# Recursive-least-squares attention plus an expert layer: factors transposed between the expert pairs

### Which function is being tuned?

```python
xn = _layernorm(x, axis=-1)
# attention branch: Q, K, V of 128 columns, and per batch a scan over the 2048 tokens
def step(carry, qkv):
    A, M = carry                       # A starts as the identity, M as zero
    q, k, v = qkv
    s_t = jnp.sum(k * q, axis=-1, keepdims=True)
    u = k / (jnp.linalg.norm(k, axis=-1, keepdims=True) + EPS)
    Au = jnp.einsum('bij,bj->bi', A, u)
    denom = 1.0 + jnp.sum(u * Au, axis=-1, keepdims=True)
    A = A - jnp.einsum('bi,bj->bij', Au, Au) / denom[..., None]
    z = Au / denom
    alpha = s_t * z
    M = M + jnp.einsum('bi,bj->bij', v, alpha)
    o = jnp.einsum('bij,bj->bi', M, q)
    return ((A, M), o)
attn = O @ Wo.T + bo
# expert branch: 8 experts of 256 x 256, the 2 best of each token, gates renormalised
gate = jax.nn.softmax(xn @ Wg + bg, axis=-1)
topk_vals, topk_idx = jax.lax.top_k(gate, 2)
y = jnp.einsum('bsi,eoi->bseo', xn, We) + be
out = x + attn + jnp.einsum('bseo,bse->bso', y, gate_sparse)
```

### What does the change do?

- The 33 transposes of a round go to TensorE in three parts (10, 11 and 11 columns of the factor, the reciprocals with the first), after the pairs 23, 24 and 25 of the 36; VectorE alone evicts them, and stages the first two chunks.
- In the panel loop ScalarE stages the factor and VectorE forms `LT`; GpSimd has no part in it. In the output loop ScalarE stages the factor instead of GpSimd.
- The second round uses `YTs` and `YT` again instead of its own pair, and GpSimd writes the identity into `YT` at the start of both rounds.
- v is loaded in the second round, one chunk with each of the pairs 10 to 25, into columns 0 to 127 of `GR`, which are not read any more; the buffer `vin` and the loads in the output loop are gone.

```diff
...
+    Y_PARTS = ((0, 10), (10, 21), (21, 32))
+    Y_AFTER = 23
+    V_AFTER = SLOTS + 2
...
-            YTs4 = sb("YTs4", [P, NP, BLK])
-            YT4 = [sb(f"YTl{i}", [P, B, P]) for i in range(2)]
...
-            vin = [sb(f"vin{i}", [P, B, H]) for i in range(2)]
...
                     sp.dma_start(xs[slot][:, t], rows[r][bass.ds(at, P), :]).then_inc(xs_loaded[slot], 16)
-
-
-            sp.wait_ge(v_stored[0], 16 * K // 2)
-            sp.wait_ge(v_stored[1], 16 * K // 2)
-
-            def load_v(k, par):
-                sp.dma_start(vin[par][:], v_dram[k]).then_inc(v_loaded[par], 16)
+                k = n - PAIRS - V_AFTER
+                if k == 0:
+                    sp.wait_ge(v_stored[0], 16 * K // 2)
+                    sp.wait_ge(v_stored[1], 16 * K // 2)
+                    sp.wait_ge(blocks_gathered, 2 * NJ)
+                if 0 <= k < K:
+                    sp.dma_start(GR[:, grp(k), 0:P], v_dram[k]).then_inc(v_loaded, 16)
...
@@ -645,18 +647,14 @@
                 sp.dma_start(out_v[k], obuf[par][:]).then_inc(out_stored[par], 16)
 
             for k in range(2):
-                load_v(k, k)
                 load_x_again(k, k)
             for s in range(SLOTS):
                 sp.wait_ge(ys_sent[s], RANKS * PAIRS // SLOTS * 32)
-            sp.wait_ge(y_full, 3 * NJ)
+            sp.wait_ge(y_full, len(Y_PARTS) * NJ)
             load_ys(0, 0)
             load_ys(1, 1)
             for k in range(K):
                 par = k % 2
-                if k + 2 < K:
-                    sp.wait_ge(vs_ready, k + 1)
-                    load_v(k + 2, par)
                 store_out(k, par)
...
                     pool.wait_ge(panel_full, j * K)
-                    pool.wait_ge(update_full, j * K)
-                last = j == NJ - 1
-                for par in range(0 if last else 2):
-
+                for par in range(2):
                     gp.tensor_copy(YT[par][:], ident[:].unsqueeze(1).broadcast_to([P, B, P])).then_inc(yt_blank, 1)
-                    st.done(gp.memset(LT[par][:], 0.0))
+                    if j == 0:
+                        gp.memset(LT[par][:], 0.0).then_inc(lt_blank, 1)
...
-                if last:
...
-                def stage_yt(g, par):
-                    for h in range(2):
-                        rows = block_rows(j, h)
-                        gp.tensor_copy(YT[par][rows, :, rows], YTs[rows, grp(g), :]).then_inc(yt_ready, 1)
-                        pool.wait_ge(yt_ready, g * 2 + (2 * j * K + h + 1))
-
-                def make_lt(g, par):
...
-                        gp.tensor_tensor(LT[par][rows, :, cols], GR[rows, grp(g), cols],
-                                                RDall[rows, grp(g)].unsqueeze(2).broadcast_to([BLK, B, BLK]),
-                                                ALU.mult).then_inc(lt_ready, 1)
-                        pool.wait_ge(lt_ready, g * 2 + (2 * j * K + h + 1))
...
-            def stage_yt4(g, par, done):
-                pool.wait_ge(w_full, done)
-                for h in range(2):
-                    rows = block_rows(NJ - 1, h)
-                    gp.tensor_copy(YT4[par][rows, :, rows], YTs4[rows, grp(g), :]).then_inc(yt_ready, 1)
-
-                    pool.wait_ge(yt_ready, g * 2 + (2 * (NJ - 1) * K + h + 1))
...
+            pool.wait_ge(ys_full, RANKS * PAIRS)
...
-                stage_yt4(k + 2, par, k + 1)
...
-                act.wait_ge(y_full, 3 * j + 2)
-                for h in range(2):
-                    rows = slice(HALF * h + BLK * j, HALF * h + BLK * (j + 1))
-                    ins = copy(yts[rows, :, 0:BLK // 2].rearrange("c p i -> c i p"),
-                               pYb[0:BLK, :, h * HALF:(h + 1) * HALF])
-                ins.then_inc(y_kept, 1)
...
-                    for h in range(2):
-                        rows = slice(HALF * h + BLK * j, HALF * h + BLK * (j + 1))
-                        copy((YT4 if last else YT)[g][rows, :, rows], yts[rows, grp(g), :]).then_inc(yt_ready, 1)
...
-                with act.Fori(0, K) as g:
-                    keep_panel(g)
...
+                def stage_yt(g, par):
+                    for h in range(2):
+                        copy(YT[par][y_rows(j, h), :, y_rows(j, h)], YTs[y_rows(j, h), grp(g), :]).then_inc(yt_ready, 1)
+
+                with act.Fori(0, K // 2 - 1) as i:
+                    for par in range(2):
+                        keep_panel(i * 2 + par)
+                        stage_yt(i * 2 + par + 2, par)
+                keep_panel(K - 2)
+                keep_panel(K - 1)
...
+            def stage_yt4(k, par):
+                for h in range(2):
+                    rows64 = y_rows(NJ - 1, h)
+                    copy(YT[par][rows64, :, rows64], YTs[rows64, grp(k), :]).then_inc(yt_ready, 1)
 
...
             keep_w(0, 0, None)
+            stage_yt4(2, 0)
+            keep_wt(0)
             keep_w(1, 1, None)
-            keep_wt(0)
+            stage_yt4(3, 1)
...
+                if within(k + 4, K):
+                    stage_yt4(k + 4, par)
...
-                if j:
-                    dve.wait_ge(y_full, 3 * j)
...
+                for part, (c0, c1) in enumerate(Y_PARTS):
+                    dve.wait_ge(y_full, len(Y_PARTS) * j + part + 1)
+                    rd = int(part == 0)
+                    for h in range(2):
+                        if rd:
+                            v.tensor_copy(RDall[y_rows(j, h)], pYa[0:BLK, 0, h * HALF:(h + 1) * HALF])
+                        ins = v.tensor_copy(YTs[y_rows(j, h), :, c0:c1].rearrange("c p i -> c i p"),
+                                            pYa[0:BLK, rd:rd + c1 - c0, h * HALF:(h + 1) * HALF])
+                    ins.then_inc(y_kept, 1)
+                dve.wait_ge(y_kept, len(Y_PARTS) * (j + 1))
+                dve.wait_ge(yt_blank, 2 * (j + 1))
+                for g in range(2):
+                    for h in range(2):
+                        v.tensor_copy(YT[g][y_rows(j, h), :, y_rows(j, h)], YTs[y_rows(j, h), grp(g), :])\
+                            .then_inc(yt_ready, 1)
+
                 if j == 0:
                     split_gates()
                     split_out_weights()
...
-                ins.then_inc(y_rd_kept, 1)
-                dve.wait_ge(y_full, 3 * j + 3)
-                for h in range(2):
-                    rows = slice(HALF * h + BLK * j, HALF * h + BLK * (j + 1))
-                    ins = v.tensor_copy(yts[rows, :, BLK // 2:BLK].rearrange("c p i -> c i p"),
-                                        pYa[0:BLK, :, h * HALF:(h + 1) * HALF])
-                ins.then_inc(y_rd_kept, 1)
-                if j < NJ - 1:
-                    with dve.Fori(0, K) as g:
+                    dve.wait_ge(lt_blank, 2)
...
+                    def make_lt(g, par):
+                        dve.wait_ge(panel_kept, g + (j * K + 1))
+                        if not (isinstance(g, int) and g < 2):
+                            dve.wait_ge(update_full, g + (j * K - 1))
+                        for h in range(2):
+                            rows, cols = y_rows(j, h), y_rows(j + 1, h)
+                            v.tensor_tensor(LT[par][rows, :, cols], GR[rows, grp(g), cols],
+                                            RDall[rows, grp(g)].unsqueeze(2).broadcast_to([BLK, B, BLK]),
+                                            ALU.mult).then_inc(lt_ready, 1)
+
+                    def update(g):
                         dve.wait_ge(update_full, g + (j * K + 1))
                         v.tensor_tensor(GR[:, grp(g), BLK:2 * P], GR[:, grp(g), BLK:2 * P],
                                         pU[:, :, BLK:2 * P], ALU.subtract).then_inc(update_done, 1)
 
-
-            dve.wait_ge(y_kept, NJ)
-            dve.wait_ge(y_rd_kept, 2 * NJ)
+                    make_lt(0, 0)
+                    make_lt(1, 1)
+                    with dve.Fori(0, K // 2 - 1) as i:
+                        for par in range(2):
+                            update(i * 2 + par)
+                            make_lt(i * 2 + par + 2, par)
+                    update(K - 2)
+                    update(K - 1)
...
+            dve.wait_ge(v_loaded, 16 * K)
+            dve.wait_ge(ys_ready, 2 * RANKS * PAIRS)
...
-                v.tensor_tensor(Vs[:], vin[par][:], SD[:, grp(k)].unsqueeze(2).broadcast_to([P, B, H]),
+                v.tensor_tensor(Vs[:], GR[:, grp(k), 0:P], SD[:, grp(k)].unsqueeze(2).broadcast_to([P, B, H]),
                                 ALU.mult).then_inc(vs_ready, 1)
...
+            def y_transpose(j, part):
+                if part == 0:
+                    pe.wait_ge(blocks_factored, j + 1)
+                    tr(pYa[0:BLK, 0], RD[:], ident[:])
+                elif part:
+                    pe.wait_ge(y_kept, len(Y_PARTS) * j + part)
+                c0, c1 = Y_PARTS[part]
+                for c in range(c0, c1):
+                    ins = tr(pYa[0:BLK, c - c0 + (part == 0)], work[:, c], ident[:])
+                ins.then_inc(y_full, 1)
...
@@ -1829,17 +1793,9 @@
```

(95 more changed lines are left out.)

### What did one profiled run look like?

How to read it: one execution, slowest core, us unless ns; L and a number is a source line. 1 busy time by engine, 2 the same in 40 slices (tenths; PEclk the granted TensorE clock), 3 DMA queues, 4 the chain that set the end, 5 groups by cost and what they waited for, 6 DMA issues and landing times. The chain is left out here.

```text
span 799.3 us, 16619 instructions
## 1 busy us (share of the span) xinstructions
PE 714.6 (89%) x5389; PEld 603.1 (75%) x5389; DVE 496.8 (62%) x1150; ACT 409.6 (51%) x920; POOL 476.8 (60%) x547
## 2 busy tenths in 40 slices
PE   6889889969999998999998896998998986999994
PEld 3666656658997997898876675987775766999994
DVE  4887777698649469866799402332997003566663
ACT  4777768657579539950254544220454544333331
POOL 3004777497788888101377775440577774687785
PEclk9999999989999999999699999997899998999999
DMA  9502653302222540000466675000266674899996
GB/s 287 204 27 86 180 179 127 105 22 104 90 88 81 163 110 2 2 2 14 115 190 185 200 205 153 1 0 1 94 180 181 212 235 145 256 289 320 320 310 199
DMA packets 90750, 113.24 MB, mean 142 GB/s; under 512 B 8908, under 2 KB 79160, under 8 KB 90424
## 3 DMA queue, kind: packets, MB, share of 16 engines
q1 hardware_dynamic: 76856, 74.43, 31.8%
q0 software_dynamic: 13824, 37.91, 13.2%
HBM read 59.71 MB, written 52.59 MB: 140 GB/s over the span
## 5 line engine op out<-in xcount | busy, mean ns | idle before, releaser
L873 POOL DMA_INDIRECT ys<-xs x144 | 149.6, 1039 | 77.7 <-ACT xs L977 43.6
L1802 PE MATMUL pYb<-we_sb,xsT 128*128 x576 | 149.6, 400 | 6.0 <-issue 3.9
L728 POOL DMA_INDIRECT rows<-ring,place x128 | 126.5, 988 | 45.4 <-issue 43.8
L1802 PEld LDWEIGHTS pYb<-we_sb,xsT 128*128 128x128 f32 x576 | 102.0, 194 | 35.4 <-issue 25.1
L977 ACT ACTIVATE xs<-pYb,xs 128x256 f32<-128x256 f32 x144 | 60.4, 471 | 89.0 <-PE pYb L1802 89.0
L1624 PE MATMUL qb<-wq,qx 128*128 128x392 f32 x256 | 92.0, 509 | 5.8 <-DVE qkv L1234 5.8
L1436 DVE SCALAR_TENSOR_TENSOR Vr<-bank,twoI 128x512 f16<-128x512 f32 x123 | 74.8, 681 | 12.5 <-PE bank L1722 12.4
L1624 PEld LDWEIGHTS qb<-wq,qx 128*128 128x128 f32 x256 | 48.6, 198 | 40.6 <-issue 9.9
L977 ACT ACTIVATE xsT<-pYb 128x512 f32<-128x512 f32 x72 | 43.0, 597 | 56.1 <-PE pYb L1790 56.0
L977 ACT ACTIVATE Xr<-bank 128x512 f16<-128x512 f32 x100 | 56.8, 612 | 14.1 <-PE bank L1735 11.9
L1735 PE MATMUL bank<-Vr,Xr 128*128 128x128 f16 x492 | 50.2, 223 | 6.9 <-DVE Vr L1436 6.9
(11 more groups left out here) (248 smaller groups left out, 1643.5 us busy)
## 6 DMA issues: line engine op xcount, KB each, us to landing
xs<-rows SPq DMA_DIRECT2D x144, 129.0 KB, 2.4
yin<-ys SPq DMA_DIRECT2D x32, 512.0 KB, 5.6
ring<-in_x SPq DMA_DIRECT2D x16, 512.0 KB, 8.7
xin<-in_x SPq DMA_DIRECT2D x16, 512.0 KB, 6.5
out<-obuf SPq DMA_DIRECT2D x16, 512.0 KB, 3.4
v_dram<-qkv SPq DMA_DIRECT2D x16, 256.0 KB, 2.6
vin<-v_dram SPq DMA_DIRECT2D x16, 256.0 KB, 6.4
ys<-xs POOLq DMA_INDIRECT x144
```

Of the source, the lines that this page charges most:

```text
L728: gp.indirect_dma_start(rows[r], bass.IndirectOffsetOnAxis(ap=place[:, q, r, t:t + 1], axis=0), ring[q % 3][:, t, columns(r)], None).then_ ...
L873: gp.indirect_dma_start(ys[r], bass.IndirectOffsetOnAxis(ap=xs[slot][:, t, id_of(r)].bitcast(I32), axis=0), xs[slot][:, t, x_of(r)], None) ...
L1802: ins = mm(pYs[n % 2][:, t], xsT[n % 2][:, t, c], we_sb[:, c, bass.ds(at, D)], start=(c == 0), stop=(c == DC - 1))
```

### How long did it take before?

| | |
|---|---|
| time, median of 3 runs | 803.81 us (802.05 to 804.4) |
| profiled execution, time | 801.08 us |
| profiled execution, span | 799.3 us |
| mean granted TensorE clock | 0.961 of full speed |
| busy, share of the span: PE / DVE / ACT / POOL | 89% / 62% / 51% / 60% |
| DMA, mean over the span | 142 GB/s |

### Did it help?

Run time went down by 1.8%.

The changed kernel takes 789.01 us (788.74 to 789.41, 4 runs) where the kernel before, on the same chip, takes 804.04 us (802.05 to 804.4, 4 runs): a ratio of 0.9818 with a 95% interval of 0.9801 to 0.9836, so 15.0 us less. In a second sitting it took 788.36 us beside 804.32, a ratio of 0.9804 (0.9781 to 0.9827). The traced execution of the kernel before took 801.08 us, about 3 us less than its median, so the two traces differ by only 11.8 us (spans 799.3 and 787.5).

A forecast was written before the change was run, and what follows sets the result against it. It took transposes and staging to hold up the first panel, GpSimd's adds the first output, and busy DMA engines the output loop. Savings of 13 + 6 = 19 us took 803.8 to about 785 us, range 777 to 793.

The forecast's parts named there:

- 9 us net in the first round: End of the first expert round: transposes done during the pairs save about 8.5 us and some 1 us, less 1 us charged.
- 13 us by the first output: Start through first output: GpSimd's adds end last, at 668.2 us instead of the first output at 681.35; 13 us saved in all.
- GpSimd's last send of expert rows to DRAM: End of the second round: the yin loads follow this send at 664.35 us, taken to come 9 us earlier.
- The landing of the expert rows: Between GpSimd's last send and its adds: loaded data land within 8.1 us, then 4.8 us of adding.
- 6 us in the output loop: Output loop, DMA 0.99 busy: removing v's loads saves about half of 0.8 us a step, 6 us in 15 steps.
- the counter-case: Second expert round: v's loads fill the DMA engines, 26 pairs cost 23 us, giving about 808 us; slower had chance 0.04.

### Why was the prediction right, and where it was not?

The prediction said 785 us, 777 to 793, and the kernel takes 789.01 instead of 804.04 us. The main cause of the gain is the one that it named: the 33 transposes, their evictions and the first staging no longer stand between a round's last expert pair and its first panel. With these parts of the change alone, and v still loaded in the output loop, the kernel took 785.89 us beside 802.36, all of the gain; v moved alone gave 805.50 us beside 802.36, none of it. No run separates the transposes from the staging that moved between engines in the loops. But the traces show no gain inside these loops: with v still in it the output loop took 118.2 us instead of 118.0, and in the changed kernel the panel loop took 48.9 us instead of 48.2 from VectorE's first subtraction to its last.

- **9 us net in the first round: right.** The prediction took off 8.5 us of waiting and 1 us of slow products and charged 1 us, which is 8.5, rounded up. From TensorE's gather of the diagonal blocks that begins the first round to the one that begins the second, the two traces of the changed kernel show 8.6 and 8.8 us less. The first panel product starts 0.2 us before ScalarE scales the last expert output instead of 9.3 us after, and its first eight products take 1.68 us, not 3.08. The transposes delayed the pairs by about 1.5 us (the last output is 2.6 us later in the trace, of which 1.1 were there before the round began). The panel loop nearly kept its pace, 6.6 us for two chunks against 6.5.
- **13 us by the first output: the sum nearly right, by luck.** From the first round's gather to the first sum into `obuf` the two traces of the changed kernel are 12.2 and 12.7 us shorter, but two of the terms were off and made up for each other. GpSimd's last send of expert rows to DRAM was taken to be 9 us earlier; counted from that gather it is 5.6 us earlier, because the second round lost 3 us. The landing of the expert rows made up for most of it: bounded at 8.1 us, it took 5.4 (loads issued at 659.85 us, add at 665.29).
- **6 us in the output loop: wrong, and the step that failed.** The prediction read a DMA share of 0.99 at 322 GB/s as the pace of the loop and took half of v's 0.8 us a step, since "a step also waits for adds and loads in turn". That wait was the whole pace. Every second step uses the same buffers, and the round trip through them (output, store and loads, landing, two adds) takes 14.5 to 15.0 us, with v in the queue or without; the loop gained 0.7 us. With one of GpSimd's two adds left out two steps fell from 15.0 to 13.8 us, TensorE's pace, at the same bytes. With v in the loop as well they took 13.9 us, and the DMA engines moved 349 GB/s: 322 was what the chain asked for, not what they can give.
- **v's loads in the second expert round: the counter-case was right in kind, not in size.** The prediction's own sum charged nothing for them; its strongest way to the other side was that they fill the DMA engines and cost 23 us. The DMA share rose from 0.62 to 0.91, and the cost is about 3 us, which neither part of the change has alone: from the first to the last of the round GpSimd's sends take 95.0 us before, 95.2 with v alone, 95.7 with the transposes alone, 98.6 with both. The loads halve TensorE's lead over these sends, from ScalarE's output of a pair to GpSimd's first send of it (5.1 to 2.4 us at the pair before the transposes), and the transposes need more lead than is left, so GpSimd waits 1.2 and 2.0 us. Moving the transposes six pairs later in that round did not help (789.23 beside 788.36 us): where they then begin the lead was 1.3 us.

Whether the changed kernel as a whole is slower for having v moved is not settled. The stages say so: 3 us lost in the second round against 0.9 gained in the loop. So does the kernel before with v alone moved (0.27 to 0.73% slower), and with one add left out the kernel took 777.68 us with v moved and 776.13 with v in the loop. But the changed kernel with and without v's move was timed in different sittings, and the ratios to the kernel before, 0.9818 and 0.9824, show no difference.

### What carries over to other kernels?

A high DMA busy share does not show a limit by itself: follow one buffer from its output to its next output through the waits, and compare that round trip, divided by the number of buffers, with the step. Work put into the gaps of a pipelined stage is free only while the stage's lead lasts, so read the lead (from the producer's start to the consumer's, item by item) at the place where it goes, and do not spend the same lead twice: here v's loads and the transposes drew on one lead. Work that stands between two stages, with most engines waiting for it, is worth moving into the stage ahead: it was 8.6 us in the first round here.

### What did the runs show of the hardware?

The DMA busy share and the rate went to 1.06 and 349 GB/s in a kernel (v in the output loop, one add left out) that moves the same bytes as the kernel before, which stood at 0.99 and 322 GB/s. The Trainium skill's page Perfetto Trace Analysis, section Identifying the Most-Contended Engine, says to judge DMA by the HBM rate and not by occupancy, which sixteen engines make misleading. The traces agree that a share of 0.99 was no limit, but not that the rate would have told it: both rose together, by 7 and 8%, once the kernel's own chain was shorter.

VectorE's product `Vs` takes 0.68 us, but up to 2.76 us where GpSimd adds: in the changed kernel it starts at 748.11 us, 0.18 us after GpSimd's add at 747.93, and ends 0.55 us after that add's end. The Trainium skill's page SBUF — State Buffer, section SBUF: two separate sides, says that the two engines share a port pair as an exclusive lock, and that a VectorE operation with two SBUF inputs and a GpSimd operation that reads SBUF wait for each other in full. This trace agrees: all six `Vs` that start during an add end 0.54 or 0.55 us after it. These waits do not pace the output loop: with one add left out, 12 of the 16 `Vs` still took 1.8 to 2.8 us while TensorE was busy 20.00 of 20 us.
